# Moving two tiles of the MLP's first matmul ahead of the last quarter of rows, in a three-block transformer on eight cores

## The chip, the cores and the metric

One Trainium2 chip, 8 cores. Each core computes one of the eight sequences of the batch, with the same program and no exchange between cores. The metric is the time on the device in microseconds, that of the slowest core.

## What is computed

One sequence has 2048 rows of 1024 features. A full attention block (16 heads of 64, rotary positions) comes first, then two layers of windowed attention (8 heads, windows of 512) with a gated MLP. A residual sum and a layer norm close each of the two parts. The two layers matter here:

```python
def _layer(x, wqkv, qs, ksc, wo, lg, lb, w1, b1, w2, b2):
    h = shift_token(x)              # second half of the features comes from the row before
    q, k, v = split(h @ wqkv)       # l2norm and xpos rotation of q and k
    x = x + local_attention(q, k, v) @ wo
    h = shift_token(x)
    h = (h - mu) / sqrt(var + 1e-5) * lg + lb
    a, g = split(h @ w1 + b1)       # 1024 -> 2 x 2730
    x = x + (a * gelu(g)) @ w2 + b2
    return x
```

## The kernel before

Rows are worked in 16 tiles of 128 (t = 0 to 15), and in 4 quarters of 512 (b = 0 to 3). A planner, the class `Plan`, runs once on the host and writes a list of steps. Every engine's program then walks the same list in order and does its own part of each step, so the order of the steps is the order of each engine's queue. Within a step TensorE does projections (`segs`) before an MLP tile. VectorE and ScalarE finish the step's jobs first (`done`), then what is listed in `ex`, and then the MLP tile's part.

**The MLP's first matmul.** It has 22 chunks of the hidden width (cc = 0 to 21) by 4 quarters b, so 88 tiles a layer, called (cc, b) here. A tile is 16 matmuls of 512 columns on TensorE (L1242), 8 for the linear half and 8 for the gate, in a pair of PSUM banks. ScalarE applies Gelu to the gate half (L1595). VectorE multiplies it with the linear half into `H2` (L1350), which frees the pair; that is the tile's eviction. The first nine tiles of a layer use three pairs (`mlp_pair`: tile i uses pair i % 3 and waits for tile i - 3), as banks 6 and 7 are still used by other jobs; later ones use four. Which tile comes at which place is set by the plan; the bank pair goes by the place.

**The last quarter of rows.** The attention's output projection ("o" jobs, L1209) of rows t = 12 to 15 is done after the first two MLP tiles. VectorE adds the residual (L1481). SyncE spills each row tile to DRAM (L799), waits for it, and reads the second half of the features back shifted by one row (L803); it does so for one row tile after the other, in one queue. The norm of a row tile is then made in four parts:

- `L1`, statistics, on VectorE (L1389, L1393), which wait for the shifted reload;
- `LA`, the reciprocal root of the variance, on ScalarE (L1577, L1579), which needs another table than Gelu;
- `L2`, the norm itself, two operations on VectorE (L1407, L1411);
- "h", eight transposes on TensorE (L1190) and a copy out of PSUM by ScalarE (L1622).

Only with rows 12 to 15 transposed and copied can a tile (cc, 3) run; `tensor_hidden` waits for it. For these four row tiles the order is written out by hand in `Plan.layer`: with `first` = (0,0), (0,1), (0,2), (1,0), (1,1), (1,2), (2,0), (2,1), (2,2), it runs tiles 0 and 1 of the list, the output projections, tiles 2 and 3, then a step with all four `L1`, then the fifth tile with all four `LA` and the first `L2`, and from there one tile, one `L2` and one "h" in turn. The remaining 79 tiles follow in `rest`.

**Weights.** `W1` has four slots, one for each chunk modulo 4. Chunks 0 to 3 are loaded when the last projection to queries of the layer is through (L923). GpSimd issues the load of a later chunk (L950) in the step of tile (cc, 3), once the chunk in that slot has been read. In the step of each tile from the tenth on it also issues a slice of the second matmul's weights (L956), and waits for row 15's transposes before that.

Of the kernel before, what the change touches and what calls it, by code (L numbers as in the profile page):

```python
# [28 lines left out]
NHC = HIDP // 128  # L29
# [139 lines left out]
def layer_units(w):  # L169


    if w > 0:
        return LAYER_TILES
    return [LAYER_TILES[0], LAYER_TILES[1], LAYER_TILES[2][:1]]


class Plan:
# [200 lines left out]
    def layer(self, l):  # L378
        self.begin.append(self.now())
        self.wide = True  # L380
        rows = [j for j in self.queue if j[1][0] == "W"]
        self.queue = [j for j in self.queue if j[1][0] != "W"]
        self.window_jobs(l, 0)

        for i, j in enumerate(rows):
            self.queue.insert(min(i + i // 2 + 1, len(self.queue)), j)
        for w in range(NW):
            if w + 1 < NW:
                self.window_jobs(l, w + 1)
            rest = LP * len(layer_units(w))  # L390
            for c in range(LP):
                n = len(self.chunks)
                self.chunks.append(("l", l, w, c))
                tiles = layer_units(w)
                for i in range(len(tiles)):
                    while not self.unit_ready(l, w, c):
                        if self.norms and self.norms[0][0] <= self.now():
                            self.norm(8)
                        else:
                            self.step(8)  # L400
                    self.wide = False
                    fill = max(4, -(-self.mm_left() // rest))
                    rest -= 1
                    self.norm(fill // 2)
                    u = len(self.units)
                    self.units.append((n, i, i == 0, i == len(tiles) - 1))
                    self.step(fill, qk=u)
        while self.queue or self.open or self.pend:
            self.step(8)

        first = [(cc, b) for cc in range(3) for b in range(3)]
        for cc, b in first[:2]:
            self.step(mlp=(l, cc, b))
        for t in range(12, 16):
            for h in range(2):
                self.push("o", l, t, h)
        while self.queue or self.open:
            self.step(8)
        for cc, b in first[2:4]:
            self.step(mlp=(l, cc, b))  # L420
        for what in ("L1", "LA"):
            for t in range(12, 16):
                self.later[self.now() + (what == "LA")].append((what, l + 1, t))
        self.step(8)
        for k, (cc, b) in enumerate(first[4:]):
            if k < 4:
                self.later[self.now()].append(("L2", l + 1, 12 + k))
            self.step(mlp=(l, cc, b))
            if k > 0:
                self.push("h", l, 11 + k, 0)  # L430
                self.step(8)
        while self.later or self.lns or self.queue:
            self.step(8)
        rest = [(cc, 3) for cc in range(3)] + [(cc, b) for cc in range(3, NHC) for b in range(4)]
        for cc, b in rest:
            self.step(mlp=(l, cc, b))
        for t in range(NT):
            self.step(w2=(l, t))
            if l == 0 and t > 0:
                self.push("Y", l, t - 1, 0)  # L440
                self.step(8)
            if l == 1:
                self.later[self.now()].append(("L1", 3, t))
                self.later[self.now()].append(("LA", 3, t))
                self.later[self.now()].append(("L2", 3, t))
        if l == 0:
            self.push("Y", l, NT - 1, 0)
            self.step(8)
        while self.later:
            self.step()  # L450
# [1206 lines left out]
```

## Time and profile before

| | us |
|---|---|
| median of 3 runs | 2444.74 |
| lowest and highest run | 2296.75, 2567.76 |
| the profiled execution | 2300.41 |
| its slowest core, first to last instruction (core 2) | 2298.9 |
| its fastest core (core 0) | 2281.3 |
| TensorE busy on core 2 | 2064.6 (90%) |
| VectorE busy | 1134.9 (49%) |
| ScalarE busy | 1124.9 (49%) |
| GpSimd busy | 679.1 (30%) |

A profile row gives an engine, a line of the kernel, an operation and its tiles, with start and duration. In brackets stands how long the engine was idle before, and what released it. All rows are of core 2, the slowest, where nothing else is said. The two stages in question lie at 1085 to 1121 us (first layer) and at 1835 to 1869 us (second layer).

### The profile page before, as it was taken

What the parts mean: (1) busy time and instruction counts of PE and PEld (TensorE: products, weight loads), DVE (VectorE), ACT (ScalarE), POOL (GpSimd) and SP (SyncE); (2) the same over time, 40 slices, a digit from 0 to 9 for tenths busy, and PEclk for the clock granted to TensorE, in tenths of its full rate; (3) what the DMA queues carried; (4) which work ended last, traced back from release to release, by engine and by line L of the source; (5) the groups of instructions that cost most, each with busy time, mean ns of one, the idle gap of its engine ahead of it and who ended that gap; (6) DMA issues with size and microseconds to landing.
All of it is one profiled execution on the core that took longest, in us unless ns stands there. A gap on an engine that the chain in (4) does not pass through costs nothing.

```text
span 2298.9 us, 33402 instructions; the slowest of 8 cores (2281.3 to 2298.9 us)
## 1 busy us (share of the span) xinstructions
PE 2064.6 (90%) x10119; PEld 849.7 (37%) x10320; DVE 1134.9 (49%) x1759; ACT 1124.9 (49%) x1340; POOL 679.1 (30%) x558
## 2 busy tenths in 40 slices
PE   5999999989889778888899999997788889999998
PEld 2323222222223333333444444443333344444443
DVE  5565566555747756776322221115677742222354
ACT  2488889888777247675312211215667532212100
POOL 3243244433434564420110002226442011000453
PEclk9999999999999889999999999999998999999999
DMA  8200010300103240234562214423024356221343
GB/s 226 38 10 1 10 29 19 65 10 1 50 25 111 95 153 28 87 109 145 117 112 37 37 19 109 139 86 117 28 84 111 133 127 116 37 37 19 126 159 128
DMA packets 51929, 177.68 MB, mean 77 GB/s; under 512 B 6704, under 2 KB 7088, under 8 KB 49584
## 3 DMA queue, kind: packets, MB, share of 16 engines
q1 hardware_dynamic: 36640, 124.15, 15.4%
q0 software_dynamic: 15120, 51.39, 13.1%
q8 instruction: 93, 1.52, 0.3%
q14 instruction: 76, 0.62, 0.1%
HBM read 184.95 MB, written 41.95 MB: 99 GB/s over the span
## 4 chain that ended last, share of the span: by engine, by line
PE 71%; DVE 10%; issue 7%; ACT 5%; DMA 3%; POOL 2%; SPq 1%; DVEq 0%; ACTq 0%; POOLq 0%
PE PS L1242 24%; PE PS L1257 13%; PE PS L1119 8%; PE PS L1056 6%; PE PS L1162 5%; PE PS L1154 2%; PE PS L1175 2%; PE PS L1203 2%; PE PS L1199 2%; PE PS L1209 1%; PE PS L1131 1%; DMA spill_x<-ARENA 1%; ACT ARENA L1522 1%; DMA ARENA<-x 1%; DVE ARENA L1431 1%
## 5 line engine op out<-in xcount | busy, mean ns | idle before, releaser
L1522 ACT ACTIVATE ARENA<-PS,gbias 128x1024 bf16<-128x1024 f32 x512 | 552.1, 1114 | 98.8 <-PE PS L1057 97.5
L1242 PE MATMUL PS<-ARENA 128*128 128x512 bf16 x2634 | 586.4, 382 | 6.1 <-DVE ARENA L1350 3.1
L1242 PEld LDWEIGHTS PS<-ARENA 128*128 128x128 bf16 x2688 | 264.6, 99 | 324.0 <-issue 13.7
L1595 ACT ACTIVATE ARENA<-PS,b_s 128x512 f32<-128x512 f32 x168 | 115.2, 687 | 465.0 <-PE PS L1242 464.9
L1350 DVE SCALAR_TENSOR_TENSOR ARENA<-PS,b_s,ARENA 128x512 bf16<-128x512 f32 x168 | 126.1, 750 | 429.6 <-ACT ARENA L1595 429.4
L1119 PE MATMUL PS<-ARENA 128*128 128x512 bf16 x1002 | 302.9, 387 | 13.1 <-ACT ARENA L1522 8.1
L1257 PE MATMUL PS<-ARENA 128*128 128x512 bf16 x1379 | 306.1, 382 | 5.9 <-DVE ARENA L1344 4.4
L1056 PE MATMUL PS<-ARENA 64*128 64x512 bf16 x512 | 200.5, 392 | 13.7 <-ACT ARENA L1522 11.3
L1057 PE MATMUL PS<-ARENA 64*128 64x512 bf16 x512 | 201.2, 393 | 0.0
L1257 PEld LDWEIGHTS PS<-ARENA 128*128 128x128 bf16 x1408 | 137.8, 98 | 170.2 <-issue 9.7
L950 POOL DMA_DIRECT2D ARENA<-l_w x36 | 19.0, 528 | 579.2 <-PE PS L1242 578.3
L1533 ACT ACTIVATE ARENA<-PS,lbias 128x1024 bf16<-128x1024 f32 x144 | 154.6, 1084 | 55.7 <-PE PS L1074 55.5
L892 POOL TENSOR_TENSOR ARENA<-ARENA 128x512 bf16<-128x512 f32 x64 | 83.2, 1300 | 319.5 <-DVE ARENA L1456 319.5
L1162 PE MATMUL PS<-ARENA 128*128 128x512 bf16 x490 | 152.9, 391 | 5.8 <-DVE ARENA L1439 2.2
L1289 DVE COPY ARENA<-PS 128x1024 f32<-128x1024 f32 x64 | 78.2, 1221 | 151.1 <-PE PS L1119 114.4
L1203 PE MATMUL PS<-ARENA 128*128 128x512 bf16 x496 | 131.2, 396 | 22.5 <-DVE ARENA L1431 14.7
L909 POOL TENSOR_TENSOR ARENA<-ARENA 128x512 f32<-128x512 f32 x64 | 87.4, 1365 | 212.3 <-DVE ARENA L1431 210.8
L1356 DVE TENSOR_TENSOR ARENA<-PS,ARENA 128x1024 f32<-128x1024 f32 x32 | 39.2, 1225 | 206.8 <-PE PS L1257 189.4
L1056 PEld LDWEIGHTS PS<-ARENA 64*128 64x128 bf16 x512 | 47.5, 93 | 233.8 <-issue 233.7
L1119 PEld LDWEIGHTS PS<-ARENA 128*128 128x128 bf16 x1024 | 90.9, 98 | 115.8 <-issue 42.5
L1311 DVE RECIPROCAL ARENA<-ARENA 128x128 f32<-128x128 f32 x128 | 111.9, 918 | 2.2
L1577 ACT ACTIVATE rstd<-mv,eps_s 128x1 f32<-128x1 f32 x64 | 18.6, 291 | 188.5 <-DVE mv L1393 188.4
(125 smaller groups left out, 2579.7 us busy)
## 6 DMA issues: line engine op xcount, KB each, us to landing
ARENA<-spill_x SPq DMA_DIRECT2D x80, 512.0 KB, 4.1
spill_x<-ARENA SPq DMA_DIRECT2D x64, 512.0 KB, 2.6
ARENA<-l_w POOLq DMA_DIRECT2D x44, 512.0 KB, 5.2
ARENA<-x SPq DMA_DIRECT2D x32, 512.0 KB, 6.7
ARENA<-l_w POOLq DMA_DIRECT2D x44, 256.0 KB, 8.1
ARENA<-xpos SPq DMA_DIRECT2D x8, 1024.0 KB, 7.4
ARENA<-spill_x SPq DMA_DIRECT2D x32, 256.0 KB, 2.8
out<-ARENA SPq DMA_DIRECT2D x16, 512.0 KB, 2.8
```

The costliest lines, as they stand in the source:

```text
L1056: e.matmul(S[:, 0:512], kt[0:64, i * 128:(i + 1) * 128], q[0:64, :], start=True, stop=True)
L1057: e.matmul(S[:, 512:1024], kt[64:128, i * 128:(i + 1) * 128], q[64:128, :], start=True, stop=True).then_inc(s.T_qk, 1)
L1119: k = e.matmul(bank(4 + h), m.V[a][i][:, 64 * h:64 * h + 128], P[:, h * 512:(h + 1) * 512], start=first, stop=final)
L1162: k = e.matmul(out, m.WQK[a % 2][:, c * 256 + col:c * 256 + col + 128], m.XW[b][:, c, :], start=c == 0, stop=c == 7)
L1203: k = e.matmul(out, m.LQK[:, col:col + 128], m.XW[a][:, c, :], start=c == 0, stop=c == 7)
L1242: k = e.matmul(bank(2 * p + ag), m.W1[cc % 4][:, c * 256 + ag * 128:c * 256 + ag * 128 + 128], m.XW[b][:, c, :], start=c == 0, stop=c == 7)
L1257: k = e.matmul(bank(2 * (t % 3) + h), m.H2[t // 4][cc][:, (t % 4) * 128:(t % 4 + 1) * 128], m.W2[:, cc * D + h * 512:cc * D + (h + 1) * 51 ...
L1311: e.reciprocal(r, r).then_inc(s.V_rc, 1)
L1350: e.scalar_tensor_tensor(m.H2[b][cc], bank(2 * mlp_pair(i)[0]), b1c[:, cc:cc + 1], m.GL[i % 3], ALU.add, ALU.mult).then_inc(s.V_h2, 1)
L1522: e.activation(exps(u), bank(2 * (u % 2), 2), AF.Exp, bias=gbias[a % 2][:, b:b + 1], scale=GSCALE).then_inc(s.S_exp, 1)
L1533: e.activation(exps(u).rearrange("p (h t) -> p h t", h=2)[:, :, 0:width], bank(2 * (u % 2), 2).rearrange("p (h t) -> p h t", h=2)[:, :, 0: ...
L1595: e.activation(m.GL[i % 3], bank(2 * mlp_pair(i)[0] + 1), AF.Gelu, bias=b1c[:, NHC + cc:NHC + cc + 1]).then_inc(s.S_gel, 1)
```

## The change

In `Plan.layer`, so in both layers: the fifth tile, (1,1), is put in front of the four `L1`, behind tiles (0,2) and (1,0). The five tiles that are interleaved with the norms and transposes are then (1,2), (2,0), (2,1), (2,2) and, new there, (3,0). Tile (3,0) is taken out of the rest, which now begins with (0,3), (1,3), (2,3), (3,1). All 88 tiles are still done; nothing else is edited.

```diff
         while self.queue or self.open:
             self.step(8)
-        for cc, b in first[2:4]:
+        for cc, b in first[2:5]:
             self.step(mlp=(l, cc, b))
         for what in ("L1", "LA"):
             for t in range(12, 16):
                 self.later[self.now() + (what == "LA")].append((what, l + 1, t))
         self.step(8)
-        for k, (cc, b) in enumerate(first[4:]):
+        for k, (cc, b) in enumerate(first[5:] + [(3, 0)]):
             if k < 4:
                 self.later[self.now()].append(("L2", l + 1, 12 + k))
             self.step(mlp=(l, cc, b))
...
-        rest = [(cc, 3) for cc in range(3)] + [(cc, b) for cc in range(3, NHC) for b in range(4)]
+        rest = [(cc, 3) for cc in range(3)] + [(3, b) for b in range(1, 4)] + [(cc, b) for cc in range(4, NHC) for b in range(4)]
```

## Rows read from the trace of the kernel before

**Rows 1.** The page: chain that ended last, by engine, and the costliest TensorE group.
```profile
PE 71%; DVE 10%; issue 7%; ACT 5%; DMA 3%; POOL 2%; SPq 1%; DVEq 0%; ACTq 0%; POOLq 0%
...
L1242 PE MATMUL PS<-ARENA 128*128 128x512 bf16 x2634 | 586.4, 382 | 6.1 <-DVE ARENA L1350 3.1
```

**Rows 2.** Timeline of TensorE, first layer: start us, duration us, what [idle before].
```profile
1085.36 13.98 PE L1242 MATMUL PS<-ARENA 128*128 128x512 bf16 x63
1104.01 1.01 PE L1190 MATMUL PS<-ident_s,ARENA 128*128 128x128 bf16 x8 [4.67 <-DVE ARENA L1411]
...
1110.70 0.61 PE L1190 MATMUL PS<-ident_s,ARENA 128*128 128x128 bf16 x8
...
1114.60 0.61 PE L1190 MATMUL PS<-ident_s,ARENA 128*128 128x128 bf16 x8
...
1120.66 9.66 PE L1242 MATMUL PS<-ARENA 128*128 128x512 bf16 x43 [1.54 <-DVE ARENA L1350]
```

**Rows 3.** Timeline of TensorE, second layer.
```profile
1835.25 13.98 PE L1242 MATMUL PS<-ARENA 128*128 128x512 bf16 x63
1853.24 0.61 PE L1190 MATMUL PS<-ident_s,ARENA 128*128 128x128 bf16 x8 [4.02 <-DVE ARENA L1411]
...
1858.83 0.61 PE L1190 MATMUL PS<-ident_s,ARENA 128*128 128x128 bf16 x8
```

**Rows 4.** The chain that ended last, first layer: start us, us, what.
```profile
1092.43 4.75 DMA spill_x<-ARENA
1097.25 2.67 DMA ARENA<-spill_x
...
1102.57 1.30 DVE ARENA L1411
```

**Rows 5.** Timeline of VectorE, first layer.
```profile
1093.44 0.75 DVE L1350 SCALAR_TENSOR_TENSOR ARENA<-PS,b_s,ARENA 128x512 bf16<-128x512 f32 x1 [2.76 <-ACT ARENA L1595]
1094.11 0.68 DVE L1389 BATCH_NORM_STATS2 stats<-ARENA 128x6 f32<-128x512 f32 x1
...
1095.09 0.67 DVE L1389 BATCH_NORM_STATS2 stats<-ARENA 128x6 f32<-128x512 f32 x1
...
1100.01 0.69 DVE L1389 BATCH_NORM_STATS2 stats<-ARENA 128x6 f32<-128x512 f32 x1 [2.91 <-DMA ARENA<-spill_x]
```

**Rows 6.** Timeline of VectorE, second layer.
```profile
1844.00 0.68 DVE L1389 BATCH_NORM_STATS2 stats<-ARENA 128x6 f32<-128x512 f32 x1
...
1849.25 0.69 DVE L1389 BATCH_NORM_STATS2 stats<-ARENA 128x6 f32<-128x512 f32 x1 [2.26 <-DMA ARENA<-spill_x]
```

**Rows 7.** Windows, first layer: stretch, length, busy by engine, granted clock, DMA share, GB/s.
```profile
1099.00:1104.00 5.00, 0.34 (x2) 0.03 (x1) 3.53 (x5) 2.70 (x5) 0.00 (x0) 0.89 0.94 346
1104.00:1106.00 2.00, 1.78 (x10) 1.27 (x12) 1.88 (x2) 1.24 (x2) 0.00 (x0) 0.50 0.58 238
...
1120.00:1125.00 5.00, 4.34 (x21) 2.02 (x22) 0.42 (x1) 0.98 (x2) 0.18 (x1) 1.00 0.02 5
```

**Rows 8.** Timeline of ScalarE, first layer: the table load ahead of the roots.
```profile
1095.25 1.28 ACT L1577 ACT_TABLE_LOAD   x1 [1.98 <-DVE mv L1393]
```

**Rows 9.** GpSimd: first weight load of the stretch, and landings of L950.
```profile
1124.82 0.54 POOL L950 DMA_DIRECT2D ARENA<-l_w  x1 [98.45 <-PE PS L1242]
...
DMA to landing us min/median/max: 5.0/5.1/8.5
```

**Rows 10.** Timelines of TensorE, cores 3 (first layer) and 7 (second layer).
```profile
1093.90 1.01 PE L1190 MATMUL PS<-ident_s,ARENA 128*128 128x128 bf16 x8 [3.74 <-DVE ARENA L1411]
...
1848.34 1.01 PE L1190 MATMUL PS<-ident_s,ARENA 128*128 128x128 bf16 x8 [5.99 <-DVE ARENA L1411]
```

**Rows 11.** Windows over the rest of the first matmul, both layers, core 2.
```profile
1121.00:1380.00 259.00, 257.74 (x1178) 117.40 (x1200) 55.53 (x74) 50.87 (x75) 23.04 (x44) 1.00 0.36 59
...
1869.00:2128.00 259.00, 257.74 (x1178) 117.42 (x1201) 55.56 (x74) 50.84 (x74) 25.39 (x45) 1.00 0.35 59
```

## The prediction

> **What bounds the kernel now.** I read the page first: the chain that ended last lies on TensorE for 71% of the span, and the costliest TensorE line is L1242, the MLP's first matmul; over its 2634 records it sat idle for only 6.1 us [rows 1]. So the kernel is bound by TensorE, and a change that moves two of its tiles can only pay where TensorE waits. I then looked at TensorE's timeline where the last four norms are made, once per layer. In the first layer four tiles run without a break from 1085.36 to 1099.34 (64 matmuls, 63 of them recorded), then TensorE is idle for 4.67 us until row tile 12's transpose at 1104.01 [rows 2]. The second layer shows the same figure with 4.02 us [rows 3]. These two pauses are what the change is about.
>
> Next I asked who ends the pause. The chain of waits gives it: the spill of the last row tile (4.75 us), its shifted reload (2.67 us), and then VectorE's statistics at 1100.01 [rows 4, 5]. VectorE's timeline agrees: after tile (1,0)'s eviction at 1093.44 it takes the statistics of rows 12, 13 and 14 at one per 0.98 us, and then sits idle 2.91 us for the reload of row 15 [rows 5]; in the second layer 2.26 us [rows 6]. Row 12's own norm is queued behind row 15's statistics, since the plan lists all four statistics ahead of all four norms, so the transposes wait for a transfer that they do not use.
>
> **Granted clock.** The pause costs more than its length. In 1099 to 1104 the granted clock averages 0.89 and in 1104 to 1106 it is 0.50, that is 1.2 GHz in place of 2.4 GHz; by 1120 to 1125 it is 1.00 [rows 7]. Row 12's transposes and the tile behind them take from 1104.01 to 1110.70, 6.69 us, where the next such pair takes 3.90 us (1110.70 to 1114.60): 2.79 us lost [rows 2]. In the second layer it is 1853.24 to 1858.83, 5.59 us against 3.90: 1.69 us [rows 3].
>
> **The change part by part.** It removes and adds no instruction. Per layer, the tile that was fifth now stands ahead of the four statistics, and tile (3,0) is the tenth, ahead of row 15's transposes. After them one tile fewer is left.
>
> *TensorE.* One tile is 13.98 / 4 = 3.50 us [rows 2]. TensorE's order up to the pause is four tiles before and five after; all of the fifth falls into the pause if row 12's transpose does not move. The tile needs a pair of banks whose last user (tile 3 of the order) has left at 1093.44, so it waits for nothing.
>
> *VectorE.* What does move is its queue. The eviction of the fifth tile was behind the statistics and is now ahead of them. VectorE can make it only when that tile has ended, one tile later than the eviction at 1093.44, and so the statistics of row 12 start 3.50 us later: at 1094.11 + 3.50 = 1097.61 [rows 5]. Three at 0.98 us bring row 15's to 1097.61 + 2.94 = 1100.55. The reload is there at 1100.01, so the queue now comes last, by 0.54 us. Behind row 15's statistics the norm of row 12 is as before. So transpose 12 comes 0.54 us later and the first layer gains 3.50 - 0.54 = 2.96 us. In the second layer: 1844.00 + 3.50 + 2.94 = 1850.44 against 1849.25, so 1.19 us late [rows 6], and 3.50 - 1.19 = 2.31 us gained. The remaining pauses: 4.67 - 2.96 = 1.71 and 4.02 - 2.31 = 1.71 us. Sum of both layers 5.27 us.
>
> *ScalarE.* The Gelu of the moved tile comes ahead of the four reciprocal roots, so there are still one table load into the roots and one out of them. The load is made when row 12's statistics are in (1095.25 for statistics begun at 1094.11, 1.28 us) [rows 8]. It moves with them: from 1098.75 to 1100.03. VectorE wants the first root only for the second operation of norm 12, which starts 2.56 us behind the start of row 15's statistics (1102.57 against 1100.01) [rows 4, 5], so at 1103.11. That leaves 3.1 us for the root. Cost nothing; without that cover the table load's 1.28 us would be on the path.
>
> *DMAs.* SyncE's spills and reloads wait for the output projections' evictions, which are not moved. On GpSimd's queue the step of tile (3,0) issues the first slice of the second matmul's weights, and waits for row 15's transposes first. Next in that queue is the load of W1 chunk 4, issued at 1124.82, once tile (0,3), which began at 1120.66, has been read [rows 9, 2]; that wait still ends last, so the load is issued as early behind tile (0,3) as now. Its use comes one tile sooner: 6 tiles behind the start of (0,3) and not 7. The lead shrinks from 7 x 3.50 - 4.16 = 20.3 us to 16.8 us. The landings of this line take 5.0 to 8.5 us [rows 9]. Cost nothing; if a landing took longer than 16.8 us, the excess would be on the path.
>
> *After the transposes.* The wait of 1.54 us ahead of 1120.66 [rows 2] stays: tile (0,3) needs row 15's transposes copied out, and ScalarE makes that copy behind the Gelu of the tile before. The tile before is (3,0) now, with the same Gelu. The later norms are covered: norms 13 to 15 have a tile each on TensorE.
>
> *Clock.* No row shows a pause of 1.7 us in front of transpose 12. The bounds are: the clock stays at 2.4 GHz and 2.79 + 1.69 = 4.48 us come back; or it falls as before and nothing does. The nearest row is the pause of 1.54 us ahead of 1120.66, and behind it the granted clock is 1.00 in 1120 to 1125 [rows 7]. I take the full 4.48 us. The Trainium skill, page "TensorE: Matmul & The Clock Gate", section "What's actually happening", has the array throttled by default and released by activity; this trace agrees, with 0.50 behind the long pause and 1.00 behind dense work [rows 7].
>
> *Sum.* 5.27 + 4.48 = 9.75 us. The profiled execution took 2300.41 us, its slowest core 2298.9 us of that. The three runs shown have a median of 2444.74 us and go from 2296.75 to 2567.76; the profiled one stands 0.2% above the lowest of them, so I predict for an execution like it: 2300.41 - 9.75 = 2290.7 us. The other cores are not far off: their pauses before transpose 12 go from 3.74 us (core 3, first layer) to 5.99 us (core 7, second layer) [rows 10]. Where the reload is so late that VectorE's queue never comes last, the whole tile is gained: at most 2 x 3.50 + 2 x 2.79 = 12.6 us.
>
> **Rivals.** *A, as summed*: 9.75 us gained, 2290.7 us. Chance 0.58.
>
> *B, the clock falls nevertheless.* The pause becomes shorter but still ends in the low clock. For it: core 3's pause of 3.74 us is already followed by transposes of 1.01 us, against 0.61 us at full clock [rows 10, 2], so the fall doesn't need the whole of the longest pause. Against it: the row behind 1.54 us. Only 5.27 us are gained: 2295.1 us; one layer of two gives about 2293. Chance 0.22.
>
> *C, the change doesn't do what it says.* If VectorE's queue and not the reload set the pause, each tile put ahead of the statistics would push transpose 12 by as much as it fills, and nothing would be gained: 2300 us. For it: the queue does become last in both layers by my sum. Against it: 2.91 and 2.26 us of idle ahead of row 15's statistics [rows 5, 6], which have to be used up first; it decides only where that idle is near zero. Chance 0.08.
>
> *D, the other side: slower by a lower clock in the dense stretches.* The change makes the stretch of matmuls denser on all cores, and behind it lie two stretches of 259 us in which TensorE is busy for 257.74 us at a granted clock of 1.00 [rows 11]. If the chip granted less there, each hundredth would cost 5.2 us; from 0.02 on (10.4 us) the gain is gone, and for 2% slower than now it takes 46 + 10 us, about 0.11. Against it: the stretches are as dense now, and the change alters two pauses of under 5 us in 2300. The rows know 1.00 and 0.50 only [rows 7]; a quarter of the way, 0.875, is 518 x (1 / 0.875 - 1) = 74 us: 2365 us. Chance 0.05. The Trainium skill, page "TensorE: Matmul & The Clock Gate", section "Wait — 56ns, not 53.3ns?", warns that dense matmuls on three or more cores of a die bring that die to 13/16 of the clock; as an estimate by that page both stretches would cost 518 x 3/13 = 120 us more, and no row of this execution shows it.
>
> The 0.07 left are for gains above 12.6 us or small losses that I can't name.
>
> **How the numbers follow.** The likeliest case gives 2290.7. The range goes down to 2283 (12.6 us gained, from a run like the lowest, which is 3.7 us under the profiled: 2284.1, and 1 us for rounding) and up to 2303 (case C, and half a tile of unlucky order). It leaves out D and the unnamed, some 0.12 to 0.15. A measurement of this kernel can tell about 2% from no change, 46 us, and A, B and C all lie within it: faster by over 2% 0.01, within 2% 0.95, slower by over 2% 0.04, from D.
>
> **What would show it.** In the timeline of TensorE: five tiles without a break, then a pause of about 1.7 us ahead of transpose 12, in both layers. In that of VectorE: an eviction ahead of row 12's statistics, and no idle, or under 1 us, ahead of row 15's. In the windows: a clock of 1.00 behind the pause, and transposes of 0.61 us; 0.50 and 1.01 us would be case B. The profile page's total for L1242 should show the same busy time. It would be wrong if the pause stays over 4 us (C), if tile (4,0) waits for a DMA, or if the dense stretches show a clock under 1.00 (D).

## The result, and the profile after

| | before | changed |
|---|---|---|
| median of 7 runs each, us | 2300.57 | 2287.76 |
| lowest and highest, us | 2294.26, 2567.76 | 2284.18, 2375.82 |
| the profiled execution, us | 2300.41 | 2287.34 |
| its slowest core (core 2 in both), us | 2298.9 | 2285.8 |
| changed / before | | 0.996, 95% interval 0.9946 to 0.9975 |

The ratio is that of runs in which no die was held at a lower clock; the median of 2444.74 us shown ahead of the prediction was of three runs, two of them disturbed in that way. 0.996 of 2300 us is 9.2 us less, with 5.8 to 12.4 us in the interval. That is far under 2%, but it is clear of zero. The prediction was 9.75 us.

The page of the changed kernel, costliest TensorE group, beside [rows 1]:

```profile
L1242 PE MATMUL PS<-ARENA 128*128 128x512 bf16 x2634 | 583.7, 381 | 5.9 <-DVE ARENA L1350 3.1
```

The same 2634 records have 2.7 us less busy time (586.4 before): fewer of them ran at the low clock. TensorE's timeline in the first layer, beside [rows 2]:

```profile
1081.37 17.43 PE L1242 MATMUL PS<-ARENA 128*128 128x512 bf16 x78
1100.69 0.61 PE L1190 MATMUL PS<-ident_s,ARENA 128*128 128x128 bf16 x8 [1.89 <-DVE ARENA L1411]
1101.13 3.62 PE L1242 MATMUL PS<-ARENA 128*128 128x512 bf16 x16
...
1114.54 10.73 PE L1242 MATMUL PS<-ARENA 128*128 128x512 bf16 x48 [1.54 <-DVE ARENA L1350]
...
1825.71 17.43 PE L1242 MATMUL PS<-ARENA 128*128 128x512 bf16 x78
1845.31 0.61 PE L1190 MATMUL PS<-ident_s,ARENA 128*128 128x128 bf16 x8 [2.17 <-DVE ARENA L1411]
...
1859.16 21.10 PE L1242 MATMUL PS<-ARENA 128*128 128x512 bf16 x95 [1.54 <-DVE ARENA L1350]
```

Five tiles run without a break (17.43 us, 13.98 us for four: a tile is 3.45 us). The pause is 1.89 us where it was 4.67, and 2.17 us where it was 4.02. The tile behind the transposes takes 3.62 us where it took 5.63, and the 1.54 us ahead of tile (0,3) are still there. VectorE, first layer and then the last statistics of the second, beside [rows 5, 6]:

```profile
1092.90 0.75 DVE L1350 SCALAR_TENSOR_TENSOR ARENA<-PS,b_s,ARENA 128x512 bf16<-128x512 f32 x1 [2.70 <-ACT ARENA L1595]
1093.57 0.68 DVE L1389 BATCH_NORM_STATS2 stats<-ARENA 128x6 f32<-128x512 f32 x1
...
1096.70 0.69 DVE L1389 BATCH_NORM_STATS2 stats<-ARENA 128x6 f32<-128x512 f32 x1
...
1841.32 0.69 DVE L1389 BATCH_NORM_STATS2 stats<-ARENA 128x6 f32<-128x512 f32 x1 [0.41 <-DMA ARENA<-spill_x]
```

The eviction of the moved tile (1092.90) stands ahead of row 12's statistics (1093.57), and 2.91 and 2.26 us of idle ahead of row 15's have shrunk to under 0.5 us. The granted clock behind the pause, beside [rows 7]:

```profile
1098.00:1103.00 5.00, 3.11 (x21) 1.54 (x20) 4.31 (x4) 3.92 (x6) 0.00 (x0) 1.00 0.67 265
1103.00:1105.00 2.00, 2.00 (x17) 1.10 (x15) 1.91 (x3) 0.10 (x1) 0.00 (x0) 1.00 0.01 4
```

**A measure for the stretch.** Core spans scatter by several us for reasons outside the change: the stretch began at 1081.37 us after and at 1085.36 us before, with the same program ahead of it. So the experiments are read by the stretch itself. I take the time from the start of the first tile behind the output projections to the start of the first tile behind row 15's transposes, in the profiled execution, as a mean over 8 cores and 2 layers, and subtract 3.45 us for each tile in it. What is left, the *rest of the stretch*, is transposes, waits and lost clock. What was saved is twice its distance from the 10.68 us of before. The ratio is that of whole runs, beside the kernel before on the same chip:

| kernel | tiles in it | stretch, us | rest, us | pause ahead of row 12's transposes, us (least to most) | saved in 2 layers, us | ratio, 95% interval |
|---|---|---|---|---|---|---|
| before | 7 | 34.83 | 10.68 | 4.92 (3.74 to 5.99) | | |
| changed | 8 | 33.01 | 5.41 | 1.73 (1.65 to 2.17) | 10.5 | 0.996 (0.9946 to 0.9975) |
| changed again | 8 | 33.93 | 6.33 | 2.13 (1.65 to 3.16) | 8.7 | 0.9954 (0.9937 to 0.9972) |
| one more tile ahead | 9 | 36.42 | 5.37 | 1.65 (1.65 to 1.65) | 10.6 | 0.9948 (0.9928 to 0.9967) |
| one tile fewer ahead | 6 | 33.01 | 12.31 | 8.38 (6.93 to 10.62) | -3.3 | none |
| filler in the pause | 7 | 32.77 | 8.62 | 1.29 (0 to 2.36), behind filler | 4.1 | 0.9982 (0.997 to 0.9994) |
| norm 12 first, no tile moved | 7 | 29.53 | 5.38 | 0.99 (0.92 to 1.60) | 10.6 | 0.9953 (0.9939 to 0.9968) |
| changed, norm 12 first | 8 | 32.64 | 5.04 | 0.93 (0.93 to 0.94) | 11.3 | 0.9952 (0.9937 to 0.9966) |
| changed, copy covered | 8 | 31.49 | 3.89 | 1.81 (1.65 to 2.72) | 13.6 | 0.9933 (0.9911 to 0.9955) |
| all three | 8 | 30.93 | 3.33 | 0.93 (0.93 to 0.94) | 14.7 | 0.9922 (0.9907 to 0.9937) |
| all three, again | 8 | 30.92 | 3.32 | 0.93 (0.92 to 0.94) | 14.7 | 0.9931 (0.9907 to 0.9955) |
| both orders, no tile moved | 7 | 28.04 | 3.89 | 1.04 (0.92 to 1.79) | 13.6 | 0.9923 (0.9902 to 0.9944) |

Each stretch is read in one execution. The changed kernel gave 5.41 us once and 6.33 us the other time, so where the reload of row 15 can come last, a difference under 1 us a layer says little.

### The profile page after: what moved, and what is told of

Its sections match the earlier page's. It is cut to its first block, busy times and chain, and to the rows that moved or that the text cites. A ratio compares the mean times of both kernels' runs of the same rounds, so it can differ in the third digit from the quotient of the medians.

```text
span 2285.8 us, 33402 instructions; the slowest of 8 cores (2263.7 to 2285.8 us)
## 1 busy us (share of the span) xinstructions
PE 2056.4 (90%) x10119; PEld 846.7 (37%) x10320; DVE 1137.1 (50%) x1759; ACT 1125.2 (49%) x1340; POOL 678.7 (30%) x558
## 3 DMA queue, kind: packets, MB, share of 16 engines
q8 instruction: 93, 1.52, 0.3%
## 4 chain that ended last, share of the span: by engine, by line
PE 71%; DVE 11%; issue 7%; ACT 5%; DMA 3%; POOL 2%; SPq 1%; DVEq 0%; ACTq 0%; POOLq 0%
PE PS L1242 24%; PE PS L1257 13%; PE PS L1119 9%; PE PS L1056 6%; PE PS L1162 5%; PE PS L1154 2%; PE PS L1175 2%; PE PS L1203 2%; PE PS L1199 2%; DMA spill_x<-ARENA 1%; PE PS L1209 1%; PE PS L1131 1%; DVE ARENA L1431 1%; ACT ARENA L1522 1%; DVE ARENA L1430 1%
## 5 line engine op out<-in xcount | busy, mean ns | idle before, releaser
L1242 PE MATMUL PS<-ARENA 128*128 128x512 bf16 x2634 | 583.7, 381 | 5.9 <-DVE ARENA L1350 3.1
L1242 PEld LDWEIGHTS PS<-ARENA 128*128 128x128 bf16 x2688 | 263.5, 98 | 321.8 <-issue 9.2
L1350 DVE SCALAR_TENSOR_TENSOR ARENA<-PS,b_s,ARENA 128x512 bf16<-128x512 f32 x168 | 126.0, 750 | 426.3 <-ACT ARENA L1595 426.1
L1056 PE MATMUL PS<-ARENA 64*128 64x512 bf16 x512 | 201.0, 392 | 12.9 <-ACT ARENA L1522 10.6
L1203 PE MATMUL PS<-ARENA 128*128 128x512 bf16 x496 | 132.3, 399 | 22.7 <-DVE ARENA L1431 14.7
L950 POOL DMA_DIRECT2D ARENA<-l_w x36 | 19.0, 528 | 385.1 <-PE PS L1242 385.1
```

The costliest lines, as they stand in the source:

```text
L1056: e.matmul(S[:, 0:512], kt[0:64, i * 128:(i + 1) * 128], q[0:64, :], start=True, stop=True)
L1203: k = e.matmul(out, m.LQK[:, col:col + 128], m.XW[a][:, c, :], start=c == 0, stop=c == 7)
L1242: k = e.matmul(bank(2 * p + ag), m.W1[cc % 4][:, c * 256 + ag * 128:c * 256 + ag * 128 + 128], m.XW[b][:, c, :], start=c == 0, stop=c == 7)
L1350: e.scalar_tensor_tensor(m.H2[b][cc], bank(2 * mlp_pair(i)[0]), b1c[:, cc:cc + 1], m.GL[i % 3], ALU.add, ALU.mult).then_inc(s.V_h2, 1)
```

## The experiments

**How many tiles ahead.** First, the changed kernel beside others on one chip.

> The changed kernel once more beside the others on this chip. Both theories: 9 us under the kernel before, ratio 0.996; pauses of 1.65 to 2.2 us ahead of row 12's transposes, all at full clock.

It came out at 0.9954. This was not as expected in two points: the pauses went up to 3.16 us and not to 2.2, and in 5 of 16 places the clock fell after all. Core 3, first layer, is the clearest:

```profile
1071.24 17.43 PE L1242 MATMUL PS<-ARENA 128*128 128x512 bf16 x80
1091.83 0.61 PE L1190 MATMUL PS<-ident_s,ARENA 128*128 128x128 bf16 x8 [3.16 <-DVE ARENA L1411]
1092.28 5.30 PE L1242 MATMUL PS<-ARENA 128*128 128x512 bf16 x16
```

VectorE had waited 1.41 us for row 15's reload there:

```profile
1087.84 0.69 DVE L1389 BATCH_NORM_STATS2 stats<-ARENA 128x6 f32<-128x512 f32 x1 [1.41 <-DMA ARENA<-spill_x]
```

So with five tiles ahead it depends on the execution which comes last, the reload or VectorE's queue. The next run puts a sixth ahead (shown against the changed kernel).

```diff
-        for cc, b in first[2:5]:
+        for cc, b in first[2:6]:
...
-        for k, (cc, b) in enumerate(first[5:] + [(3, 0)]):
+        for k, (cc, b) in enumerate(first[6:] + [(3, 0), (3, 1)]):
...
-        rest = [(cc, 3) for cc in range(3)] + [(3, b) for b in range(1, 4)] + ...
+        rest = [(cc, 3) for cc in range(3)] + [(3, b) for b in range(2, 4)] + ...
```

> Six tiles behind the output projections instead of four (before) and five (changed): tile (1,2) also goes ahead of the statistics, and (3,1) is interleaved behind (3,0). Theory 1 (with five tiles VectorE's own queue already sets the pause: last eviction, four statistics, norm 12): the pause on TensorE stays at 1.65 us in both layers, on all cores, and the time is that of the changed kernel within 1 us, ratio to the kernel before 0.996. Theory 2 (the reload of row 15 still sets the pause): the sixth tile fills it too, the pause is 0 to 0.3 us and a further 3 us are gained, ratio 0.9947. No low clock behind the pause under either.

Theory 1 holds to the hundredth: 1.65 us in all 16 places. Core 1:

```profile
1081.02 20.88 PE L1242 MATMUL PS<-ARENA 128*128 128x512 bf16 x96
1103.56 0.61 PE L1190 MATMUL PS<-ident_s,ARENA 128*128 128x128 bf16 x8 [1.65 <-DVE ARENA L1411]
```

```profile
1096.01 0.75 DVE L1350 SCALAR_TENSOR_TENSOR ARENA<-PS,b_s,ARENA 128x512 bf16<-128x512 f32 x1 [2.70 <-ACT ARENA L1595]
1096.68 0.68 DVE L1389 BATCH_NORM_STATS2 stats<-ARENA 128x6 f32<-128x512 f32 x1
...
1099.59 0.67 DVE L1389 BATCH_NORM_STATS2 stats<-ARENA 128x6 f32<-128x512 f32 x1
...
1102.12 1.28 DVE L1411 SCALAR_TENSOR_TENSOR ARENA<-ARENA,rstd 128x1024 bf16<-128x1024 f32 x1 [0.17 <-DVE ARENA L1407]
```

Four statistics and norm 12 follow the eviction without any wait for a DMA. So 1.65 us is the floor of this order: a further tile would push the queue by as much as it fills (more than six were not run). The gain of the sixth tile is only that the late reloads are covered too.

The other way, three tiles ahead. Tile (2,2) goes behind row 15's transposes here, where it also covers the copy.

```diff
-        for cc, b in first[2:4]:
+        for cc, b in first[2:3]:
...
-        for k, (cc, b) in enumerate(first[4:]):
+        for k, (cc, b) in enumerate(first[3:8]):
...
-        rest = [(cc, 3) for cc in range(3)] + ...
+        rest = [first[8]] + [(cc, 3) for cc in range(3)] + ...
```

> The other way: three tiles behind the output projections instead of four, and (2,2) behind row 15's transposes. Theory 1 (row 12's transposes come at the time that the reload of row 15 sets, whatever TensorE does): the pause grows by one tile, 3.5 us, to 8.4 us in the mean of cores and layers (7.2 to 9.5); the low clock behind it costs no more than before, about 2 us; (2,2) covers the 1.5 to 1.7 us ahead of (0,3). 1.8 us a layer slower than before, ratio 1.0015. Theory 2 (the pause follows TensorE's own order): it stays at 4.9 us and the ratio is 0.9985 by the cover alone.

Core 2 had the longest pause. TensorE, and then VectorE's statistics of row 15:

```profile
1079.04 10.52 PE L1242 MATMUL PS<-ARENA 128*128 128x512 bf16 x48
1100.17 1.01 PE L1190 MATMUL PS<-ident_s,ARENA 128*128 128x128 bf16 x8 [10.62 <-DVE ARENA L1411]
...
1096.18 0.69 DVE L1389 BATCH_NORM_STATS2 stats<-ARENA 128x6 f32<-128x512 f32 x1 [4.57 <-DMA ARENA<-spill_x]
```

The mean pause is 8.38 us, 3.46 more than the 4.92 of before: one tile. The rest of the stretch grew by 1.63 us a layer (12.31 against 10.68), where theory 1 said 1.8. The ratio is missing because it would rest on one execution, 2297.90 us beside a median of 2294.3 us, so the 3.3 us stand on the stretches. Together the runs with three to six tiles show that row 12's transposes have a time of their own, set by the reload of row 15 up to four tiles and by VectorE's queue from six on; five is where the two meet.

**The low clock.** The kernel before, with useless matmuls in the pause.

```diff
+NFILL = 16
...
                     elif kind == "h":
+                        if a == 12:
+                            for c in range(NFILL):
+                                e.matmul(out, ident, m.XW[0][:, c % NF, :], start=True, stop=True)
                         e.wait_ge(s.V_ln, ln_index(l + 1, a) + 1)
```

> The kernel before, its order untouched, with 16 matmuls of 128x512 added ahead of row 12's transposes in each layer; their result is overwritten and serves nothing. They take 3.5 us of the pause of 4.67 and 4.02 us. Theory 1 (part of the cost of the pause is the low clock behind it, which the work brings on only by leaving TensorE idle): the transposes of row 12 come at the same distance from the output projections as before, but take 0.61 us and not 1.01, and the tile behind them 3.6 us and not 5 to 6; 2.8 + 1.7 = 4.5 us less on core 2, ratio 0.998. Theory 2 (the slow tile behind the pause has another cause, as the DMA traffic of that moment or the Gelu table load): it stays slow and the time does not change, ratio 1.000.

Theory 1: 0.9982, and the interval leaves out 1. 32 added matmuls made the kernel 4.1 us faster by the stretches. Core 4, first layer; before, this core paused for 4.49 us here and the tile behind took 5.60 us:

```profile
1094.11 3.62 PE L1185 MATMUL PS<-ARENA,ident_s 128*128 128x512 bf16 x16
1099.30 0.61 PE L1194 MATMUL PS<-ident_s,ARENA 128*128 128x128 bf16 x8 [1.57 <-DVE ARENA L1415]
1099.74 3.62 PE L1246 MATMUL PS<-ARENA 128*128 128x512 bf16 x16
```

The edit touches neither the DMA traffic nor ScalarE's table load, so neither made that tile slow. The Trainium skill, page "TensorE: Matmul & The Clock Gate", section "What's actually happening", says that the array is throttled by default and that activity releases the throttle. This run agrees, and shows that work whose result is thrown away counts as activity, 5.60 us having become 3.62. In 2 of 16 places the clock fell nevertheless, behind pauses of 2.16 and 2.36 us.

**Why norm 12 is late.** The kernel before, tiles untouched, with VectorE's and ScalarE's order changed.

```diff
         for what in ("L1", "LA"):
-            for t in range(12, 16):
+            for t in range(12, 15):
                 self.later[self.now() + (what == "LA")].append((what, l + 1, t))
         self.step(8)
+        for what, t in (("L2", 12), ("L1", 15), ("LA", 15), ("L2", 13)):
+            self.later[self.now()].append((what, l + 1, t))
         for k, (cc, b) in enumerate(first[4:]):
-            if k < 4:
+            if 1 < k < 4:
```

> The kernel before with its tiles where they were, but VectorE's and ScalarE's order changed: statistics and roots of rows 12 to 14, norm 12, then the statistics and root of row 15, then norm 13. Theory 1 (norm 12 is held up only because it is queued behind row 15's statistics, and those by the reload): transposes of row 12 come 2.8 us behind the end of row 14's statistics, the pause is 0.6 us where it was 4.67 and 4.02, no low clock; 7.5 + 4.5 = 12 us gained on core 2, ratio 0.995, more than the changed kernel although no tile is moved. Theory 2 (the wait only moves: the Gelu of the fifth tile now waits for the root of row 15 and stalls row 13 or tile 7): a new pause of 3 us ahead of row 13's transposes and a gain of 6 us or less, ratio 0.9975.

Ratio 0.9953, and the rest of the stretch is 5.38 us, the same as with the moved tile (5.41). "More than the changed kernel" did not come true, for two reasons. The pause is 0.93 us in most places and not 0.6, as VectorE waits 0.27 us for the root behind ScalarE's table load. And in all 16 places the tile behind row 13's transposes starts 0.69 to 0.84 us behind them where it was 0.44, since the eviction that frees its banks now stands behind norm 13 in VectorE's list. Core 4:

```profile
1090.10 0.21 DVE L1395 BATCH_NORM_AGGREGATE mv<-stats 128x2 f32<-128x12 f32 x1 [0.17 <-DVE stats L1391]
1090.58 1.28 DVE L1409 SCALAR_TENSOR_TENSOR ARENA<-ARENA,mv 128x1024 f32<-128x1024 f32 x1 [0.27 <-ACT rstd L1581]
1092.04 1.28 DVE L1413 SCALAR_TENSOR_TENSOR ARENA<-ARENA,rstd 128x1024 bf16<-128x1024 f32 x1 [0.17 <-DVE ARENA L1409]
1093.95 0.69 DVE L1391 BATCH_NORM_STATS2 stats<-ARENA 128x6 f32<-128x512 f32 x1 [0.63 <-DMA ARENA<-spill_x]
```

```profile
1093.47 0.61 PE L1192 MATMUL PS<-ident_s,ARENA 128*128 128x128 bf16 x8 [0.92 <-DVE ARENA L1413]
1093.91 3.62 PE L1244 MATMUL PS<-ARENA 128*128 128x512 bf16 x16
1097.94 0.61 PE L1192 MATMUL PS<-ident_s,ARENA 128*128 128x128 bf16 x8 [0.42 <-DVE ARENA L1413]
1098.78 3.61 PE L1244 MATMUL PS<-ARENA 128*128 128x512 bf16 x16 [0.23 <-DVE ARENA L1352]
```

Norm 12 ends at 1093.32, before VectorE has the reload of row 15 (0.63 us of idle up to 1093.95). Theory 2 has a grain of truth: some of the wait moves to row 13's transposes (0.42 us here, 1.23 us in the worst place), not 3 us.

The same order on top of the changed kernel:

> The changed kernel with norm 12 ahead of row 15's statistics, as in the run with the tiles in their old places. Theory 1 (both edits remove the same pause, so they don't add up): pause ahead of row 12's transposes 0.9 us where the changed kernel has 1.65 to 3.2, no low clock, 1 to 2 us a layer under the changed kernel at most; ratio to the kernel before 0.9945. Theory 2 (they remove different waits and add up): 5 us a layer from each, ratio 0.991.

Theory 1. The rest falls from 5.41 to 5.04 us, so the two edits remove the same pause. But the pause is the same in every place now (0.93 us), and the low clock of the second run of the changed kernel did not show in any of the 16. That it can't come back is not shown.

**The 1.54 us ahead of (0,3).**

```diff
-        rest = [(cc, 3) for cc in range(3)] + [(3, b) for b in range(1, 4)] + ...
+        rest = [(3, 1)] + [(cc, 3) for cc in range(3)] + [(3, b) for b in range(2, 4)] + ...
```

> The changed kernel with tile (3,1), which does not read the last quarter, put between row 15's transposes and tile (0,3). Theory 1 (the 1.54 us ahead of (0,3) are ScalarE's Gelu and copy behind the last transposes, one after the other): the wait is gone in both layers, 1.5 to 1.7 us each, ratio to the kernel before 0.9945 (3.2 us under the changed kernel). Theory 2 (it is a wait for a bank pair, that of the tile three places before): the wait moves to (3,1) and nothing is gained, ratio 0.996.

Core 0, with nothing ahead of the tile behind row 15's transposes:

```profile
1101.46 0.61 PE L1190 MATMUL PS<-ident_s,ARENA 128*128 128x128 bf16 x8
1101.91 48.29 PE L1242 MATMUL PS<-ARENA 128*128 128x512 bf16 x218
```

The wait is gone in all 16 places; with it go 1.52 us a layer (3.89 against 5.41), although one place of 16 had a low clock. Tile (3,1) stands in (0,3)'s place and so uses its banks, and it did not wait. So the wait was for the copy of row 15, not for a pair of banks, although the profile names VectorE's eviction (L1350). In the changed kernel the copy ended at 1114.29 us and an eviction that (0,3) doesn't need at 1114.31 us (1113.56 + 0.75), and the profile seems to name the later of the two:

```profile
1113.29 1.00 ACT L1622 COPY ARENA<-PS 128x1024 bf16<-128x1024 bf16 x1
```

**All together.**

> The changed kernel with both: norm 12 ahead of row 15's statistics, and (3,1) behind row 15's transposes. If the two waits are independent, a layer has only the 0.9 us ahead of row 12's transposes left; 7 to 8 us a layer under the kernel before, 15 us in all, ratio 0.9935. If VectorE's queue is by then the bound of the stretch, a new wait comes up ahead of (0,3) or of row 13's transposes and the ratio is 0.995.

The rest of the stretch is 3.33 us, 14.7 us saved in both layers. Core 0:

```profile
1078.55 17.43 PE L1244 MATMUL PS<-ARENA 128*128 128x512 bf16 x78
1096.91 0.61 PE L1192 MATMUL PS<-ident_s,ARENA 128*128 128x128 bf16 x8 [0.93 <-DVE ARENA L1413]
...
1101.86 3.61 PE L1244 MATMUL PS<-ARENA 128*128 128x512 bf16 x15 [0.44 <-DVE ARENA L1352]
```

The new wait of the second theory came as well, but small: the tile behind row 13's transposes waits for an eviction, 0.44 us here and about 0.25 us in the second layer. The ratio of 0.9922 is 18 us, 3 us more than the stretches give, so it was run again beside a version that has both orders and no tile moved ahead of the statistics; (3,0) stands behind row 15's transposes in it.

> The run with all three edits once more, beside the one without the moved tile. Both theories: pause 0.93 us in all 16 places, ratio to the kernel before 0.9935 by the sum of the stretches (14.7 us); if the 0.9922 measured first was more than scatter, it comes again and something outside the two stretches is faster too.

> The kernel before with norm 12 ahead of row 15's statistics and (3,0) behind row 15's transposes; no tile is moved ahead of the statistics. Theory 1 (the moved tile only worked around the queue order, and is worth nothing once norm 12 is no longer queued behind row 15): as good as the run with all three edits within 1 us, 7 us a layer under the kernel before, ratio 0.9935. Theory 2 (the moved tile has a worth of its own): 3 us or more behind that run, ratio 0.995.

The second measurement is 0.9931, with the stretch the same to 0.01 us. The 14.7 us (0.9936) lie inside both intervals, so scatter can explain the surplus; that nothing outside the stretches is faster is not shown. Without the moved tile the rest is 3.89 us: 0.57 us a layer, 1.1 us in all, behind the version with it. These are late reloads; on core 6 the pauses are 1.43 and 1.79 us, and elsewhere up to 1.56 us fall ahead of row 13, as on core 1:

```profile
1092.20 0.69 DVE L1391 BATCH_NORM_STATS2 stats<-ARENA 128x6 f32<-128x512 f32 x1 [1.77 <-DMA ARENA<-spill_x]
...
1096.19 0.61 PE L1192 MATMUL PS<-ident_s,ARENA 128*128 128x128 bf16 x8 [1.56 <-DVE ARENA L1413]
```

The ratios, 0.9923 and 0.9931, don't separate the two versions, and neither do the spans of the same executions, 2272.8 us without the moved tile and 2273.0 us with it as a mean over the cores. By the traces the moved tile is worth about a microsecond once norm 12 is no longer queued behind row 15; whole runs don't show even that.

## Why the prediction was right, and the step that missed

By its own steps:

*The bound and the place.* Right. The gain came from the two pauses and the clock behind them: on core 2 the first stretch went from 35.30 us with 7 tiles to 33.17 us with 8, the second from 33.53 to 33.45 us. With 3.45 us for the added tile that is 5.58 and 3.53 us, 9.11 us in all against 9.75 predicted. Core 2's span fell by 13.1 us; the other 4.0 us lie ahead of the first stretch (1085.36 against 1081.37), where the program is the same, and are scatter.

*VectorE's queue.* The mechanism is shown by the run with a sixth tile: the queue does take over, with a floor of 1.65 us (predicted 1.71). The size was off for core 2. The prediction had the queue come last by 0.54 and 1.19 us, with the reload landing as before. In the changed execution the reload landed last in both layers, visibly so in the second (0.41 us of idle), and the pauses were 1.89 and 2.17 us, so the gain from the pauses was 0.64 us short of the 5.27. The step that missed is "the reload is there at 1100.01": I took one landing as a constant. Row 15's transfer pair (spill and reload) took 4.75 + 2.67 us before [rows 4] and 4.83 + 3.23 us after:

```profile
1088.48 4.83 DMA spill_x<-ARENA
...
1093.37 3.23 DMA ARENA<-spill_x
...
1096.70 0.70 DVE stats L1389
```

*The clock.* The prediction took the whole 4.48 us for core 2, on one row, a pause of 1.54 us. In the profiled execution it came back everywhere: 0 of 16 places low, and transposes of 0.61 us. That was partly luck. Core 2's pause of 2.17 us lay beyond that row, and elsewhere a pause of 2.16 us was followed by a low clock. Case B was given 0.22. It happened in part in the second run of the changed kernel, in 5 of 16 places, at about 1.68 us each (in four of them a tile of 5.30 us and not 3.62). Taking both runs, 5 of 32 places had the low clock; a sum over cores and runs would have put the clock at a little less than all of it. One sign of the prediction contradicts this term: it said that the busy time of L1242 should stay the same, but a clock that comes back shortens it, and it fell by 2.7 us.

*ScalarE, GpSimd, the copy.* The costs were right, and one reading was not. The prediction had VectorE want the first root only for the second operation of norm 12. The kernel waits for it ahead of the first (`vector_norm`), and so does the row of core 4 with norm 12 first: 0.27 us at L1409, released by ScalarE. The two operations start 1.45 us apart, so the cover was 1.45 us less than the 3.1 us of the prediction. It was still enough: on core 2 the root of row 12 was there at 1096.59 us, and norm 12 began at 1097.80 us. The table load moved with the statistics and cost nothing. Chunk 4's load was issued at 1118.70, 4.16 us behind the start of tile (0,3) at 1114.54, exactly as far as before, and no tile waited for it:

```profile
1118.70 0.53 POOL L950 DMA_DIRECT2D ARENA<-l_w  x1 [2.64 <-PE PS L1242]
```

*The rivals.* C (the queue eats what the tile fills) is true for a sixth tile and not for the fifth. D (a lower clock in the dense stretches) did not show in the profiled execution: 1.00 over the 260 us behind the first stretch on core 2, and 1.00 on all eight cores from 1130 to 1370 and from 1870 to 2110 us. The Trainium skill, same page, says to budget 13/16 of the clock for sustained dense matmuls on all cores; that stands in the section "Seeing it yourself", and not in the one that the prediction names. The profiled execution differs from it, with 1.00.

```profile
1116.00:1376.00 260.00, 258.74 (x1182) 117.80 (x1205) 57.02 (x76) 52.62 (x77) 20.63 (x40) 1.00 0.34 59
```

*The time.* 2287.76 us is 2.9 us under the 2290.7 predicted and inside 2283 to 2303. Two errors partly cancel in it. The gain was 0.6 us smaller than predicted by the ratio (9.2 against 9.75). And the execution from which the gain was subtracted, 2300.41 us, was a long one: the four of before that the ratio compares have a mean of 2296.8 us, 3.6 us less. Subtracting 9.75 us from that mean gives 2287.1 us, and the mean measured is 2287.8 us.

## What to carry to other kernels

A tile that fills a pause pays twice if the pause is long enough to lower TensorE's clock, but it pays only until the next queue comes last; work out that queue's floor (here four statistics and a norm behind the last eviction, 1.65 us) before adding more. First ask why the pause is there: norm 12 waited for a transfer of row 15 only because of the order of VectorE's list, and changing that order gave as much as the moved tile (5.38 against 5.41 us left in the stretch). Where a wait follows a DMA, price it from several cores and layers; 16 places were in the trace, with 3.74 to 5.99 us, and I used two.

## What the hardware showed that I had not expected

The length of the pause alone did not decide the clock. Two pauses of 2.72 us ended in opposite ways, in core 4 of the version with the copy covered and in core 2 of the changed kernel's second run, both in the first layer:

```profile
1098.92 0.61 PE L1190 MATMUL PS<-ident_s,ARENA 128*128 128x128 bf16 x8 [2.72 <-DVE ARENA L1411]
1099.36 5.30 PE L1242 MATMUL PS<-ARENA 128*128 128x512 bf16 x16
...
1100.00:1102.00 2.00, 2.00 (x6) 0.76 (x5) 1.48 (x2) 0.63 (x1) 0.00 (x0) 0.50 0.14 55
```

```profile
1097.28 0.61 PE L1190 MATMUL PS<-ident_s,ARENA 128*128 128x128 bf16 x8 [2.72 <-DVE ARENA L1411]
...
1099.00:1101.00 2.00, 2.00 (x11) 0.88 (x9) 1.48 (x3) 0.00 (x0) 0.00 (x0) 1.00 0.01 4
```

The granted clock is 0.50 (1.2 GHz) in the tile of the first and 1.00 (2.4 GHz) in that of the second. The shortest pause that was followed by a slow tile was 2.16 us (core 0, filler), and another of 2.16 us (core 5, second run of the changed kernel) was not. The fall also comes late: in the first of the two, and behind the 3.16 us above, the transposes still ran in 0.61 us and only the tile behind them was slow. What decides between the two ends of such a pause stays open.
